# One spectrum with two row tables, mixing weights as three planes requested after the mixing, and fillers in four gaps

### What is the reference?

```python
# tokenizer: 16 images of 64x64, width 32, 4 layers, 12x12 modes in two corners (M1 = M2 = 12)
h = layer_norm(x @ fc0_w + fc0_b)
for i in range(4):
    x_ft = rfft2(h)
    out_ft[:, :, :12, :12]  = einsum('bixy,ioxy->boxy', x_ft[:, :, :12, :12],  w1r[i] + 1j * w1i[i])
    out_ft[:, :, -12:, :12] = einsum('bixy,ioxy->boxy', x_ft[:, :, -12:, :12], w2r[i] + 1j * w2i[i])
    h = layer_norm(irfft2(out_ft) + conv1x1(h, conv_w[i]) + conv_b[i])      # gelu after the first three
h = fc3(gelu(fc2(gelu(fc1(h)))))
# blocks
h = h + attention(ln(h))
h = h + top1_experts(ln(h))      # hidden 256, 8 experts
h = h + recurrent_attention(ln(h))
h = h + top2_experts(ln(h))      # 8 experts of width 128
```

### What was edited?

The negated copy of the spectrum is not made; all stores read the one spectrum, and the inverse column transform uses a second table with the sines negated for the first part. The store waits for the drains themselves instead of GpSimd. The weights lie as three planes -im, re, im: the load fills the last two, GpSimd writes the first, and the two pairs [re, im] and [-im, re] are read as neighbouring planes, so the copy is gone. The next layer's weights (and, after the last mixing, the constants of the blocks) are requested when both halves' mixing is done, ahead of the second half's spectrum stores. Their sums are taken from chunk 8 instead of 10, and the first of their four parts is prepared by GpSimd after chunk 9 instead of after the stage. Fillers are added in four gaps of the blocks. Beside what is shown, the host builds the table `inv_r0` (as `inv_r`, sines negated) and transposes the weights to the planes' order.

```diff
@@ -49,7 +49,8 @@
 MIX_PARTS = 4
 
 MIX_COLS = M1 // 4 * 2 * 2 * CH
-MIX_AT = 10
+MIX_AT = 8
+MIX_PLANE = M1 * KQ * CH
 
 
 def places(widths):
@@ -152,7 +157,6 @@
 
         HN = NB * M2 * NA
         ys = t_w[:, 768:768 + M1 * HN]
-        yn = t_w[:, 768 + M1 * HN:768 + 2 * M1 * HN]
         SPILL = 8
         YC = 2 * 8 * KX * UIMG + SPILL
         yd = sb("yd", [128, UNITS * YC])
@@ -209,14 +213,19 @@
         gram = sq[0:4, 0, 400:404]
         x_in = [sem(f"x_in{u}") for u in range(UNITS)]
         mixw_in, rows_in = sem("mixw_in"), sem("rows_in")
-        mv = mixw[:, :].rearrange("p (f s x y n) -> p f s x y n", f=2, s=2, x=M1, y=KQ)
+        mv = mixw[:, 0:6 * MIX_PLANE].rearrange("p (f s x y n) -> p f s x y n", f=2, s=3, x=M1, y=KQ)
 
         def sp_x(sp, u):
             sp.dma_start(xb_of(u), t["x"][u]).then_inc(x_in[u], 16)
 
         def sp_mixw(sp, layer):
 
-            sp.dma_start(mv[:, :, 0].rearrange("p f x y n -> p f (x y n)"), t["tok_mix"][layer]).then_inc(mixw_in, 16)
+            sp.dma_start(mv[:, :, 1:3].rearrange("p f s x y n -> p f (s x y n)"), t["tok_mix"][layer]).then_inc(mixw_in, 16)
+
+        def sp_mixing_done(sp, layer):
+
+            for j in range(2):
+                sp.wait_ge(aux_full[j], AX_STAGE0 + layer * AX_LAYER)
 
         with nc.Block() as block:
             @block.sync
@@ -397,7 +406,7 @@
                         at = u * YC + ((2 * (o0 + i) + v) * 2 + part) * 96 + a * 24
                         q0 = 64 * v + 32 * part
                         mm = pe.matmul(aux[j][q0:q0 + 32, 128 * i:128 * i + 128], yd[0:96, at:at + 32],
-                                       inv_r[:, :], start=True, stop=True, skip_group_check=True)
+                                       inv_r[part], start=True, stop=True, skip_group_check=True)
             mm.then_inc(inv_full[j], 1)
 
 
@@ -578,7 +587,7 @@
                     mm.then_inc(kx_full, 1)
 
             if u == 0:
-                pe.wait_ge(mix_turned, ((0 if s == 0 else l + 1) + 1) * 2 * MIX_PARTS)
+                pe.wait_ge(mix_turned, ((0 if s == 0 else l + 1) + 1) * MIX_PARTS)
             for k in range(2 * AX_MIX):
                 j, y = k % 2, k // 2
                 bank = mix_bank(k)
@@ -591,7 +600,7 @@
                             at = y * (XC + MODE) + (part * KX + j * M1 + 4 * x + g) * MODE
                             flat = k == 0 and x == 0 and g == 0
                             mm = pe.matmul(bank[32 * g:32 * g + 32, 2 * CH * x:2 * CH * x + 2 * CH], xs[:, at:at + MODE],
-                                           mv[:, j, part, 4 * x + g, y, :],
+                                           mv[:, j, 1 - part:3 - part, 4 * x + g, y, :],
                                            start=(part == 0), stop=(part == 1 and not flat), skip_group_check=True)
                     if k == 0 and x == 0:
 
@@ -724,12 +733,6 @@
                 copy(eng, j, yv[:, :, 4 * y:4 * y + 4],
                      spec_bank(y)[:, 0:384].rearrange("p (m k) -> p m k", k=4)).then_inc(spec_free[y], 1)
 
-        def pool_spectrum(pool, fwd):
-
-            for y in range(KQ):
-                pool.wait_ge(spec_free[y], fwd + 1)
-            pool.tensor_scalar(yn, ys, -1.0, None, ALU.mult).then_inc(y_ready, 1)
-
         def newton_steps(dve, m, q, c, chain, done, step, last, by, between=()):
 
 
@@ -905,8 +908,10 @@
                     pool.wait_ge(var_done, q + sum(n for k, n in VAR_STEPS.items() if k <= c))
                     pool.wait_ge(main_free, after(m, c, 4))
                     pool.tensor_tensor(rstd[:, c % 4, :], var[:, c % 4, :], mhalf[:, :], ALU.pow).then_inc(rstd_done, 2)
+                if l is not None and u == 0 and c == MIX_AT + 1:
+                    pool_mix(pool, l + 1, 0)
             if l is not None and u == 0:
-                for k in range(MIX_PARTS):
+                for k in range(1, MIX_PARTS):
                     pool_mix(pool, l + 1, k)
 
         def act_mlp(act):
@@ -934,13 +939,14 @@
         def sp_spectrum(sp, s, u, l):
 
             fwd = (0 if s == 0 else (l + 1) * UNITS) + u
-            sp.wait_ge(y_ready, fwd + 1)
+            for y in range(KQ):
+                sp.wait_ge(spec_free[y], fwd + 1)
             for half in range(2):
-                for ro, ri, src in ((0, 0, ys), (0, 1, yn), (1, 0, ys), (1, 1, ys)):
+                for ro, ri in ((0, 0), (0, 1), (1, 0), (1, 1)):
                     part = ri if ro == 0 else 1 - ri
                     rows = 64 * half + 32 * part
                     dst = y_scratch[u].rearrange("(f x r o s m) -> f r s o x m", f=2, x=M1, r=2, o=CH, s=2)[half, ri, ro]
-                    sp.dma_start(dst, src[rows:rows + 32, :].rearrange("o (x m) -> o x m", x=M1)).then_inc(y_stored, 16)
+                    sp.dma_start(dst, ys[rows:rows + 32, :].rearrange("o (x m) -> o x m", x=M1)).then_inc(y_stored, 16)
             sp.wait_ge(y_stored, fwd * 128 + 128)
             sp.dma_start(yd[0:96, u * YC:(u + 1) * YC - SPILL], y_scratch[u].rearrange("(p n) -> p n", p=96)).then_inc(yd_in[u], 16)
 
@@ -959,7 +965,8 @@
             dve.wait_ge(mixw_in, 16 * (layer + 1))
             if layer:
                 dve.wait_ge(mix_cent, MIX_PARTS * layer)
-            dve.tensor_reduce(mix_mean_of(k), mv[:, f, 0, x].rearrange("p x y (s o) -> p (x y s) o", o=CH), AX.X, ALU.add).then_inc(mix_sum, 1)
+            dve.tensor_reduce(mix_mean_of(k).rearrange("p (s n) -> p s n", s=2), mv[:, f, 1:3, x].rearrange("p s x y o -> p s (x y) o"),
+                              AX.X, ALU.add).then_inc(mix_sum, 1)
 
         def pool_mix(pool, layer, k):
 
@@ -968,12 +975,12 @@
             pool.wait_ge(mix_sum, n + 1)
             pool.tensor_scalar(mix_mean_of(k), mix_mean_of(k), 1.0 / CH, None, ALU.mult).then_inc(mix_mean, 1)
             pool.wait_ge(mix_mean, n + 1)
-            real = mv[:, f, 0, x].rearrange("p x y (s o) -> p (x y s) o", o=CH)
-            pool.tensor_tensor(real, real, mix_mean_of(k).unsqueeze(2).to_broadcast([128, MIX_ROWS // MIX_PARTS, CH]), ALU.subtract).then_inc(mix_cent, 1)
+            real = mv[:, f, 1:3, x].rearrange("p s x y o -> p s (x y) o")
+            mean = mix_mean_of(k).rearrange("p (s n) -> p s n", s=2)
+            pool.tensor_tensor(real, real, mean.unsqueeze(3).to_broadcast([128, 2, MIX_ROWS // MIX_PARTS // 2, CH]), ALU.subtract).then_inc(mix_cent, 1)
             pool.wait_ge(mix_cent, n + 1)
-            src, dst = (mv[:, f, p, x].rearrange("p x y (s o) -> p (x y) s o", s=2) for p in range(2))
-            pool.tensor_scalar(dst[:, :, 0], src[:, :, 1], -1.0, None, ALU.mult).then_inc(mix_turned, 1)
-            pool.tensor_copy(dst[:, :, 1], src[:, :, 0]).then_inc(mix_turned, 1)
+            pool.tensor_scalar(mv[:, f, 0, x].rearrange("p x y o -> p (x y o)"), mv[:, f, 2, x].rearrange("p x y o -> p (x y o)"),
+                               -1.0, None, ALU.mult).then_inc(mix_turned, 1)
 
         def store_tok(eng, u, quarters):
 
@@ -1052,35 +1059,30 @@
                 for k in range(MIX_PARTS):
                     pool_mix(pool, 0, k)
 
-                def embed():
-                    for u in range(UNITS):
-                        pool_spectrum(pool, u)
-
                 def layer(l):
                     for u in range(UNITS):
                         pool_main(pool, 1, u, l)
-                        pool_spectrum(pool, (l + 1) * UNITS + u)
 
                 def last():
                     for u in range(UNITS):
                         pool_main(pool, LAYERS, u, None)
 
-                program(pool, embed, layer, last, lambda: None)
+                program(pool, lambda: None, layer, last, lambda: None)
 
             @block.sync
             def _(sp):
-                for u in range(UNITS):
-                    sp_spectrum(sp, 0, u, None)
+                sp_spectrum(sp, 0, 0, None)
+                sp_mixing_done(sp, 0)
+                sp_mixw(sp, 1)
+                sp_spectrum(sp, 0, 1, None)
                 for l in range(LAYERS - 1):
-                    for u in range(UNITS):
-                        if u == 0:
-
-                            sp.wait_ge(main_full, base_of(1, 0, l)[0] + 1)
-                            sp_mixw(sp, l + 1)
-                        sp_spectrum(sp, 1, u, l)
-
-                sp.wait_ge(main_full, base_of(LAYERS, 0)[0] + 1)
-                sp.dma_start(mixw[:, 0:BLOCK_COLS], t["block_consts"]).then_inc(block_in, 16)
+                    sp_spectrum(sp, 1, 0, l)
+                    sp_mixing_done(sp, l + 1)
+                    if l + 2 < LAYERS:
+                        sp_mixw(sp, l + 2)
+                    else:
+                        sp.dma_start(mixw[:, 0:BLOCK_COLS], t["block_consts"]).then_inc(block_in, 16)
+                    sp_spectrum(sp, 1, 1, l)
                 store_tok(sp, 0, range(TOK_DMAS))
                 store_tok(sp, 1, (0, 1))
                 sp.wait_ge(tok_out, UNITS * TOK_DMAS * 16)
@@ -1417,6 +1419,8 @@
                                        start=True, stop=True)
```

(18 more changed lines are left out.)

### What does the profiler show before the change?

How to read it: one execution, slowest core, us unless ns; L and a number is a source line. 1 busy time by engine, 2 the same in 40 slices (tenths; PEclk the granted TensorE clock), 3 DMA queues, 4 the chain that set the end, 5 groups by cost and what they waited for, 6 DMA issues and landing times. The chain is left out here.

```text
span 954.5 us, 23119 instructions; the slowest of 8 cores (942.8 to 954.5 us)
## 1 busy us (share of the span) xinstructions
PE 851.5 (89%) x9683; PEld 594.5 (62%) x9683; DVE 508.2 (53%) x1122; ACT 492.2 (52%) x767; POOL 274.6 (29%) x194
## 2 busy tenths in 40 slices
PE   5797999999999999998989999989799993897867
PEld 4485677777877777877767878767222220555546
DVE  5755466856756856645855756747110010455635
ACT  0743755654754654753753764636578882161101
POOL 1701004753503661701681611707000001400010
PEclk9999999999999999999999999999799998998997
DMA  5003006004005203102402202400000000000000
GB/s 169 1 2 88 14 3 165 36 3 101 1 3 120 82 2 75 27 2 59 143 2 51 52 2 52 168 2 1 1 1 1 6 1 16 12 1 0 1 1 6
DMA packets 30263, 35.20 MB, mean 37 GB/s; under 512 B 27280, under 2 KB 27536, under 8 KB 28240
## 3 DMA queue, kind: packets, MB, share of 16 engines
q1 hardware_dynamic: 29708, 33.26, 13.1%
q0 software_dynamic: 384, 0.39, 0.2%
q10 hardware_dynamic: 68, 0.07, 0.0%
HBM read 23.89 MB, written 9.83 MB: 35 GB/s over the span
## 5 line engine op out<-in xcount | busy, mean ns | idle before, releaser
L882 ACT ACTIVATE h<-tp,consts 128x512 f32<-128x512 f32 x160 | 138.1, 870 | 75.9 <-PE tp L462 74.6
L907 POOL TENSOR_TENSOR rstd<-var,mhalf 128x16 f32<-128x16 f32 x48 | 139.8, 2913 | 6.4
L842 DVE TENSOR_REDUCE ssum<-sq 128x16 f32<-128x512 f32 x128 | 86.5, 681 | 55.3 <-ACT sq L871 54.9
L462 PE MATMUL tp<-consts,xn 128*128 128x128 f32 x640 | 104.8, 288 | 9.3 <-DVE xn L812 3.7
L462 PEld LDWEIGHTS tp<-consts,xn 128*128 128x128 f32 x640 | 69.5, 142 | 61.9 <-issue 41.0
L449 PE MATMUL main<-convw,h 128*128 128x128 f32 x768 | 104.7, 280 | 0.0
L871 ACT ACTIVATE sq<-main 128x512 f32<-128x512 f32 x96 | 57.3, 597 | 91.2 <-PE main L433 80.0
L449 PEld LDWEIGHTS main<-convw,h 128*128 128x128 f32 x768 | 93.2, 192 | 10.6 <-issue 10.6
L731 POOL TENSOR_SCALAR t_w<-t_w 128x1152 f32<-128x1152 f32 x8 | 25.0, 3127 | 244.7 <-DVE t_w L662 244.7
L433 PE MATMUL main<-zq,consts 64*128 64x256 f32 x384 | 87.0, 428 | 2.5 <-DVE xn L833 1.8
L399 PE MATMUL aux<-consts,yd 96*32 96x128 f32 x2048 | 70.3, 279 | 12.4 <-DVE zq L662 6.1
(11 more groups left out here) (274 smaller groups left out, 1503.6 us busy)
## 6 DMA issues: line engine op xcount, KB each, us to landing
mixw<-in_tok_mix SPq DMA_DIRECT2D x4, 2304.0 KB, 14.6
y_scratch<-t_w SPq DMA_DIRECT2D x64, 144.0 KB, 3.1
yd<-y_scratch SPq DMA_DIRECT2D x8, 1152.0 KB, 8.3
mixw<-in_block_consts SPq DMA_DIRECT2D x1, 2750.5 KB, 14.9
yd<-in_x SPq DMA_DIRECT2D x2, 384.0 KB, 7.3
consts<-in_tok_consts SPq DMA_DIRECT2D x1, 488.5 KB, 5.4
xs<-in_tok_raw SPq DMA_DIRECT2D x1, 368.5 KB, 3.5
gat<-tok,rows POOLq DMA_INDIRECT x12
```

What stands on the lines that cost most here:

```text
L462: mm = pe.transpose(tp[0 if turns else d % 2][:, 128 * i:128 * i + 128], xn[:, d % 2, 128 * i:128 * i + 128], ident[:, :])
L842: dve.tensor_reduce(ssum[:, c % 4, :], sq[:, c % 2, :].rearrange("p (n c) -> p n c", c=CH), AX.X, ALU.add).then_inc(red_done, 1)
L882: act.activation(out, in_, fn, bias=gb[:, 1, stage:stage + 1] if l is None else gb[:, 1, bass.ds(stage, 1)], scale=gb[:, 0, stage:stage + ...
L907: pool.tensor_tensor(rstd[:, c % 4, :], var[:, c % 4, :], mhalf[:, :], ALU.pow).then_inc(rstd_done, 2)
```

### How fast was the old version?

| what | value |
|---|---|
| time, median of 3 | 957.85 us (956.86 to 966.21) |
| profiled execution | 956.39 us, span of its slowest core 954.5 us (cores 942.8 to 954.5) |
| TensorE busy | 851.5 us (89%) |
| VectorE, ScalarE, GpSimd busy | 508.2, 492.2, 274.6 us |
| negation of the spectrum (L731, GpSimd) | 8 of 3127 ns, 25.0 us |
| copy in the turning of the weights (L976, GpSimd) | 0.66 us each, 4 per layer |
| load of mixing weights, issue to landing | 14.6 us, 2304 KB |
| load of a turned spectrum, issue to landing | 8.3 us |

### Did it help?

The kernel now needs 0.69% more time.

| | before | after |
|---|---|---|
| time, median of 20 runs each | 956.9 us | 964.5 us |
| ratio | 1 | 1.0069 (95% interval 1.0047 to 1.0090) |
| profiled execution | 956.39 us | 958.95 us |
| mean over the eight cores: start to the first filler of the blocks | 810.4 us | 819.0 us |
| mean over the eight cores: from there to the end | 140.7 us | 135.1 us |

The change is slower by 0.7%. In the two profiled executions it gains 5.6 us in the blocks and loses 8.6 us in the tokenizer (means of the eight cores), which makes 3.0 us, less than the timed 7.6. The ratios leave out runs in which one die was slower at a lower clock, while the medians are of all runs.

What follows compares the result with a forecast made beforehand. TensorE was taken to bound the tokenizer (busy 89%), and a serial chain of small, clock-sensitive steps the blocks. 957.9 - 1.1 - 1.9 - 2 (fillers) - 1 (tokenizer) = 951.9 us; predicted 952 us, range 945.5 to 957.5.

Steps and rivals of the forecast that it cites:

- Little of the tokenizer's change lies on the path; 0 to -2 us.: Tokenizer: less GpSimd work and earlier weight requests and stores lie mostly off the path; 0 to -2 us, counted as 1.
- The weights' slack of 8 us: Tokenizer: a layer's weights were turned at 204.0 us, TensorE reached its mixing at 212.1 us, so they had 8 us slack.
- The way to the other side: Tokenizer: GpSimd's first weight part between its powers delays three layers' scales 2 us each; clock falls despite fillers: 963 us.
- The fillers, -5 us.: Block chain: fillers in gaps after which the clock fell to 0.50 save 1.1, 1.9 and 2 us.
- The first two gaps: Blocks: ten filler records from 3.59 to 2.47 us, saving 1.1; sixteen gate records from 3.46 to 1.6, saving 1.9.
- The third gap: Blocks: the filler of the remaining gap returns nothing.
- The fourth gap: Blocks, 1.59 us gap before the expert products: 48 records from 8.86 to 4.8 us, at most 4 us, counted as 2.

### Why was the prediction wrong?

**The main cause.** The change makes GpSimd prepare the first quarter of the next layer's weights in the middle of a stage. Its subtraction (128x1152, 2.13 us) then runs into the nine small Newton steps in which VectorE computes norm factors after chunk 11, and stops one of them until it is done: 1.41 us instead of 0.17 on the core profiled. On the eight cores all 63 small steps that began during such a subtraction ended 0.04 to 0.05 us behind it. From the reduction of chunk 11 to that of chunk 12 it takes 6.60 us instead of 4.94. TensorE then idles 1.8 to 2.0 us before chunk 15, in each of 24 stages (eight cores, three stages that prepare weights), and in 15 of them its clock falls to 0.50 (2 of 24 before). With this placement alone undone the kernel took 955.4 us instead of 964.5 (0.9975 of the kernel before instead of 1.0069); with it alone added to the kernel before, 971.2 us instead of 957.7. This placement accounts for most of the loss but not for all of it: with it undone the three stages were still 0.6 us longer each than before, and the cause of that stays open.

**"Little of the tokenizer's change lies on the path; 0 to -2 us."** This is the step that failed: the tokenizer lost 8.6 us on the mean core of the profiled execution, 7.8 of them in the three stages that prepare weights. The weights' slack of 8 us was read correctly, but slack of the result says nothing of what the work does to its neighbours. The trace of before held the sign: at 184.72 us GpSimd ran the same subtraction at the end of the stage, and the Newton step that met it (184.82 us) took 2.08 us instead of 0.19. No clock drop followed it on that core:

```profile
184.72 2.13 POOL L972 TENSOR_TENSOR mixw<-mixw,mixsum 128x1152 f32<-128x1152 f32 x1
184.82 2.08 DVE L744 TENSOR_TENSOR newton_w<-rstd 128x32 f32<-128x32 f32 x1
```

The change moved a quarter of that work into the middle of the stage, where the next chunk waits for the steps, and the prediction priced that at nothing.

**The way to the other side** was named: the first weight part inside the stage delays the scales of three layers by 2 us each, 963 us, outside the stated range. Place, size and time were near the result (2.6 us per stage, 964.5 us), but the time came out near for another reason. GpSimd did not come late to its own powers: in the kernel after it waited 3.13 us for VectorE ahead of the next one, and two powers of together 5.88 us in the place of the first part left the Newton steps at 0.17 us and the time at 953.5 us.

The Trainium skill (SBUF — State Buffer, section "SBUF: two separate sides") says that VectorE and GpSimd share a pair of SBUF ports under an exclusive lock, held for the whole instruction, and that it concerns VectorE operations with two SBUF inputs or in a two-port mode. The subtraction agrees with it: on all cores, a small step issued during it ended 0.04 to 0.05 us behind it, while scales that read PSUM kept their 0.68 us. Two measurements differ from a lock that lasts as long as any GpSimd instruction, and they decide here: powers of 2.9 us stopped nothing, and beside the negation of 1.65 us a step took 0.61 us instead of 0.18 and ended about 0.95 us before it.

**The fillers, -5 us.** The direction was right. The sum came out near by luck, as its terms did not hold: the fillers alone took the kernel before from 957.7 to 953.3 us, but one term that was counted gave nothing and one put at nothing gave 1.6 us. On the mean core of the two profiled executions the blocks gained 5.6 us, part of which was chance: in another execution without the fillers (the kernel before with the first part of the weights prepared inside the stage) they were 4.2 us shorter than in the one whose page was read, 136.5 against 140.7.
- The first two gaps, forecast at 1.1 and 1.9 us: the stretch up to the first expert products shortened by 1.0 us, the one from there to the recurrent block by 3.2 us (medians of the cores). But that second stretch was just as short, 19.5 us, in the other execution without the fillers, so its 3.2 us belong to the clock of one execution. The forecast took the gate records at 1.6 us at full clock, from a window with 10 records per us; at full clock they take 2.02.
- The third gap, forecast at nothing: the stretch from the product ahead of it to the last experts shortened by 1.6 us. It took 15.7 us on all cores of the four kernels with the fillers, and 17.3 us in the median of the cores in both executions without. A further 1.7 us fell away in the recurrent block, into which no filler was put; the other execution without fillers has that too (22.9 us against 24.8 before).
- The fourth gap, forecast at 2 us of at most 4: nothing. The 48 expert records, 8.86 us on the core whose page was read, took 5.54 us on the other seven before the change. So at full clock they take 5.54 us and not the 4.8 of the forecast. The prediction read one core's clock drop as the kernel's.

### What carries over to other kernels?

Before moving work of GpSimd to an earlier, idle-looking place, list VectorE's SBUF-to-SBUF operations that run there and whether the next stage waits for them; the trace of before may hold the same collision already at another place, as it did here. A pause of one or two microseconds on TensorE can cost more afterwards, by its clock, than by itself: here a stage lost 0.9 us more to idling around chunks 11 to 15 and 1.7 us more to the clock. Read a clock drop on all cores, and in more than one execution, before pricing a cure for it.

### What did the runs show of the hardware?

- A GpSimd subtraction on 128x1152 in SBUF (2.13 us) stopped small VectorE steps on 128x32 in SBUF to its end (63 of 63 in the kernel after); GpSimd powers on 128x16 (2.91 us each) did not (VectorE's steps beside them took 0.17 to 0.21 us).
- What the clock did after much the same pause differed by core and stage: behind 24 pauses of TensorE of 1.8 to 2.0 us in one execution it stayed at full speed nine times and fell to 0.50 fifteen times, for 3.4, 6.8 or 10.2 us. In the expert products at the end the granted clock was 0.81 on cores 0 to 3 after the change; the 48 records took 6.57 to 6.59 us there and 5.54 us at full clock.
- After the same gap of 3.08 us on TensorE the ten filler records behind it ran at full clock (2.47 us) on one core of eight in one execution and on five of eight in another.
